# Attention scores issued a step ahead, maxima by pairs of banks, barriers replaced by semaphores, tile loop written out

### Which function is being tuned?

```python
x = x + tanh(g_xattn[0]) * xattn(layernorm(x), ctx, Wq, Wkv, Wo)
x = x + tanh(g_ffn[0]) * ffn(layernorm(x), gate_w, w1, w2)
# the same again for layer 1

# xattn: 16 heads of 8 numbers
attn = softmax(einsum('bqhd,bkhd->bhqk', Q, K) * SCALE)
O = einsum('bhqk,bkhd->bqhd', attn, V) @ Wo.T

# ffn: the two best of 8 experts for every token, 512 hidden
top_p, top_i = top_k(softmax(x @ gate_w), 2)
out = sum over the two of weight * (gelu(x @ w1[e]) @ w2[e])
```

### What does the change do?

The scores of groups 2 and 3 for the maxima are issued at the end of the step before, and those of groups 0 and 1 at the start of the step. DVE takes the maxima of two banks in one reduction, which needs all banks in one tensor and the score columns in another order. The two unread products that ended each step go, as do most of those in the first two steps of layer 1. The expert indices are written straight into the scattered row as integers, which takes out a cast, and a row grows from 131 to 137 words; the subtraction for the weights is made once at the end. The drains and the shared semaphore are replaced by waits for what each engine needs. The hardware loop over tiles is written out. One normalisation on ACT moves ahead in its step.

```diff
-ROW = D + 3
+ROW = D + 1 + 8
...
 def pipeline(eng, n, lead, deep, step):
-    trips = (n - lead) // UN
-    for s in range(lead):
-        step(Step(s))
-    with eng.Fori(0, trips) as i:
-        for u in range(UN):
-            step(Step(lead + u, i))
-    for s in range(lead + trips * UN, n + deep):
+    for s in range(n + deep):
         step(Step(s))
...
-            sp.wait_ge(phase, 8)
+            for r in range(UN):
+                sp.wait_ge(s_os[0][r], 16 * len(range(r, NT, UN)))
...
                 def warm_up(s):
-                    if s < 2:
-                        unread(bank[2][:, :], 4)
+                    if s == 0:
+                        unread(bank[2][:, :], 2)
...
+                def upper_scores(b):
                     S["qe"].wait(pe, b)
...
+                    S["mx"].wait(pe, b.back(1))
+                    scores_for_max(b, (2, 3))
+
+                def lower_scores(b):
                     S["ex"].wait(pe, b.back(1), 2)
-                    for g in range(G):
-                        rows32 = slice(32 * g, 32 * g + 32)
-                        mm(bank[g][:, 0:W], q_s[b.slot(2)][rows32, :],
-                           kz[rows32, b.c, :, :].rearrange("p c (j k) -> p (c j) k", j=G)[:, :, 0:KC]).then_inc(S["sc"].sem, 1)
+                    scores_for_max(b, (0, 1))
 
                 def scores(b):
-                    S["mx"].wait(pe, b, 2)
+                    S["mx"].wait(pe, b)
...
                     if live(b2):
-                        scores_for_max(b2)
+                        if b2.c == 0:
+                            upper_scores(b2)
+                        lower_scores(b2)
...
-                    if live(b2):
-                        unread(bank[2][:, :], 2)
+                    if live(b1) and b1.c > 0:
+                        upper_scores(b1)
...
+                unread(bank[2 if l == 0 else 4][:, :], 12)
+                hear(pe, f"tiles{l}")
                 if l == 0:
-                    hear(pe, "kza1_1")
-                unread(bank[4][:, :], 12)
-                end_phase(pe)
-                pe.wait_ge(phase, 4 + 8 * l)
+                    for g in range(3):
+                        hear(pe, f"kza1_{g}")
+                else:
+                    pe.wait_ge(w_copied, 2 * E)
                 pipeline(pe, NT, 8, 2, experts(l))
...
+                    if live(s) and s.c == 1:
+                        normed(s)
...
-                    for g in range(G):
-                        S["sc"].wait(dve, b, g + 1)
-                        dve.tensor_reduce(mx[r][:, G * g:G * g + G],
-                                          bank[g][:, 0:W].rearrange("p (c j k) -> p j c k", c=NC, j=G),
-                                          AX.XY, ALU.max).then_inc(S["mx"].sem, 1)
+                    for n, g in enumerate((2, 0)):
+                        S["sc"].wait(dve, b, 2 * n + 2)
+                        two = banks[:, 512 * g:512 * (g + 2)].rearrange("p (i w) -> p i w", i=2)[:, :, 0:W]
+                        dve.tensor_reduce(mx[r][:, G * g:G * (g + 2)].rearrange("p (i j) -> p i j", i=2),
+                                          two.rearrange("p i (j k) -> p i j k", j=G), AX.X, ALU.max)\
+                            .then_inc(S["mx"].sem, 1)
...
-                    dve.tensor_copy(two, topi[:, :, 0:2]).then_inc(f3.sem, 1)
...
-                    dve.tensor_tensor(gap[:, b.c - 1:b.c + 1], top[:, :, 1], top[:, :, 0], ALU.subtract).then_inc(f3.sem, 1)
...
+            def gate_gaps(l):
+                link(dve.tensor_tensor(gap[:, :], top[:, :, 1], top[:, :, 0], ALU.subtract))
+                tell(dve, f"gap{l}")
```

More of the change, by code:

```diff
@@ L179, in build @@
         lg = sb("lg", [P, 2, E])
-        top = sb("top", [P, 2, 8])
-        topi = sb("topi", [P, 2, 8], U32)
+        top = sb("top", [P, B, 8])
         oh = sb("oh", [P, 4, E])
@@ L273, in build @@
         r_col = sb("r_col", [P, NT], I32)
-        bank = [ctx.enter_context(nc.psum_tensor(f"bank{i}", [P, 512], F32)) for i in range(8)]
+        banks = ctx.enter_context(nc.psum_tensor("banks", [P, 8 * 512], F32))
+        bank = [banks[:, 512 * i:512 * (i + 1)] for i in range(8)]
         xg_dram = nc.dram_tensor("xg_rows", [E * REGION, ROW], F32, kind="Internal").ap()
@@ L281, in build @@
               ("x0", "x1", "x2", "x3", "ctx", "w0", "g0", "w1", "wa1", "wa2", "wb1", "wb2", "bias")}
-        phase = sem("phase")
         const = sem("const")
@@ L285, in build @@
         told = {k: sem("m_" + k) for k in
-                ("wide", "ident", "rows", "keep", "less", "consts", "tg", "wT", "w", "mask", "ones", "woT", "woS", "late", "gate1", "gate1S",
+                ("wide", "ident", "rows", "keep", "less", "consts", "tg", "wT", "w", "mask", "ones", "woT", "woS", "late", "gate1", "gate1S", "cols",
                  "k0_0a", "k0_0d") + tuple(f"{k}{g}" for k in ("ctxT", "ctxS") for g in range(3)) + tuple(
                     f"{k}{l}_{g}" for l in range(2) for k, n in (("k", 3), ("kzd", 3), ("kza", 3))
-                    for g in range(n)) + tuple(f"{k}{l}" for l in range(2) for k in ("count", "tiles", "gexp"))}
+                    for g in range(n)) + tuple(f"{k}{l}" for l in range(2) for k in ("count", "tiles", "gap", "gexp"))}
         def tell(eng, name):
@@ L309, in linker @@
             return link
-        ONE = dict(cmb=2, ln1=2, xn=1, t1=1, c1=1, q=1, qe=1, sc=4, mx=4, mp=2, mt=1, mtc=1, st=4, ex=4,
+        ONE = dict(cmb=2, ln1=2, xn=1, t1=1, c1=1, q=1, qe=1, sc=4, mx=2, mp=2, mt=1, mtc=1, st=4, ex=4,
                    pv=2, rc=2, wo=1, x2=1,
                    xt=1, xtc=1, id=3, wc=1, m1=1, act=FC, m2=1, oc=1)
-        PAIR = dict(rs1=4, f1=4, rs2=2, f2=2, t2=1, c2=1, lg=1, f3=9, rk=1, f4=3, cu=2)
+        PAIR = dict(rs1=4, f1=4, rs2=2, f2=2, t2=1, c2=1, lg=1, f3=7, rk=1, f4=3, cu=2)
         both = {k: sem(f"s_{k}") for k in ONE | PAIR}
@@ L338, in build @@
         block = ctx.enter_context(nc.Block())
-        def end_phase(eng):
-            eng.drain().then_inc(phase, 1)
         def apart(eng):
@@ L672, in _ @@
                 tail()
-                end_phase(pool)
-                pool.wait_ge(phase, 4 + 8 * l)
                 scatter_tiles(l)
-                if l == 0:
-                    end_phase(pool)
-                    pool.wait_ge(phase, 8)
             def finish(b):
@@ L791, in score_bank, with scores_for_max @@
                     return bank[(4, 5, 0, 1)[g]]
-                def scores_for_max(b):
+                def scores_for_max(b, groups):
+                    for g in groups:
+                        rows32 = slice(32 * g, 32 * g + 32)
+                        mm(bank[g][:, 0:W], q_s[b.slot(2)][rows32, :],
+                           kz[rows32, b.c, :, :].rearrange("p c (j k) -> p j c k", j=G)[:, :, :, 0:KC]).then_inc(S["sc"].sem, 1)
+                def upper_scores(b):
                     S["qe"].wait(pe, b)
@@ L897, in ranks @@
                 def ranks(b, s):
-                    S["f3"].wait(pe, b, 8)
+                    S["f3"].wait(pe, b, 7)
                     S["cu"].wait(pe, b.back(2))
@@ L1024, in step @@
                         S["oc"].wait(pe, t2.back(2))
+                        if l == 0 and t2.c == 0:
+                            pe.wait_ge(v_kept, B + 4)
                         bk, e2 = bank[5 + t2.slot(2)], expert_of(t2)
@@ L1047, in _ @@
                         vals(1, b, bank[3 + b // 4][:, b % 4 * NC * G * HD:])
-                    end_phase(pe)
-                    unread(bank[0][:, :], 30)
-                    pe.wait_ge(phase, 8)
+                    S["oc"].wait(pe, Step(NT - 1))
+                    unread(bank[0][:, :], 42)
         @block.scalar
@@ L1104, in exps, with normed @@
                         .then_inc(S["ex"].sem, 1)
+                def normed(s):
+                    S["rs1"].wait(act, Step(s.c | 1))
+                    S["t1"].wait(act, s.back(2))
+                    r = s.slot(2)
+                    act.activation(xn[r][:, :], x[:, seq(s)], ACT.Identity, scale=rstd[:, 1, r:r + 1],
+                                   bias=rstd[:, 3, r:r + 1]).then_inc(S["xn"].sem, 1)
                 def copied(b, o):
@@ L1122, in step @@
                         ins.then_inc(S["qe"].sem, 1)
[L1123 to L1128, removed]
+                    if live(s) and s.c != 1:
+                        normed(s)
                     if live(b2):
@@ L1164, in tail @@
                             turn(g)
-                    S["f3"].wait(act, LAST)
+                    hear(act, f"gap{l}")
                     say(act.activation(gexp[:, :], gap[:, :], ACT.Exp), f"gexp{l}")
@@ L1200, in _ @@
                 tail()
-                end_phase(act)
-                act.wait_ge(phase, 4 + 8 * l)
+                if l == 1:
+                    hear(act, "cols")
+                    hear(act, "gate1S")
                 pipeline(act, NT, 8, 1, experts(l))
-                if l == 0:
-                    end_phase(act)
-                    act.wait_ge(phase, 8)
```

(31 more changed lines are left out.)

### Where does the old version spend its time?

How to read it: one execution, slowest core, us unless ns; L and a number is a source line. 1 busy time by engine, 2 the same in 40 slices (tenths; PEclk the granted TensorE clock), 3 DMA queues, 4 the chain that set the end, 5 groups by cost and what they waited for, 6 DMA issues and landing times.

```text
span 481.5 us, 17026 instructions
## 1 busy us (share of the span) xinstructions
PE 392.5 (81%) x5380; PEld 307.2 (64%) x5416; DVE 334.6 (69%) x1259; ACT 213.5 (44%) x608; POOL 233.4 (48%) x370
## 2 busy tenths in 40 slices
PE   8699999998749999999489988898849999998000
PEld 4356666665529999996146665565738999998000
DVE  4568888888665666667349899988763666666592
ACT  3445444443614444440144544454434666666022
POOL 7213356658723455453203347776751444445266
PEclk9789999999668999999669999999886999999555
DMA  6967000001111222220300001001311222221611
GB/s 188 304 183 233 3 15 25 26 25 37 52 45 48 68 68 70 66 67 26 85 14 23 25 24 37 24 26 31 88 48 39 72 65 66 66 62 49 172 46 54
DMA packets 38674, 32.08 MB, mean 67 GB/s; under 512 B 6984, under 2 KB 32245, under 8 KB 38613
## 3 DMA queue, kind: packets, MB, share of 16 engines
q1 hardware_dynamic: 34069, 21.86, 16.8%
q0 software_dynamic: 4544, 9.41, 6.1%
HBM read 20.26 MB, written 10.99 MB: 65 GB/s over the span
## 4 chain that ended last, share of the span: by engine, by line
PE 50%; DVE 18%; POOL 11%; issue 10%; DMA 4%; ACT 3%; POOLq 1%; ACTq 1%; SPq 0%; DVEq 0%
PE bank L707 45%; DVE mx L1332 7%; POOL xg_rows L584 5%; PE bank L710 5%; DVE room L1400 2%; DVE x L1317 1%; DMA o_rows<-room,ids 1%; ACT room L1190 1%; POOLq L341 1%; POOL wa L684 1%; DVE mxp L1341 1%; DMA xg_rows<-xfa,slots 1%; ACTq L1187 1%; DMA room<-xg_rows 1%; DVE stats L1300 1%
## 5 line engine op out<-in xcount | busy, mean ns | idle before, releaser
L657 POOL DMA_INDIRECT o_rows<-room,ids x78 | 77.2, 989 | 99.8 <-DVE room L1565 49.3
L707 PE MATMUL bank<-room 128*128 128x128 f32 x624 | 87.4, 285 | 2.5 <-ACT room L1190 2.0
L707 PE MATMUL bank<-wa,room 128*128 x624 | 84.3, 279 | 0.2 <-ACT room L1185 0.2
L707 PEld LDWEIGHTS bank<-room 128*128 128x128 f32 x624 | 79.3, 199 | 5.6 <-ACT room L1190 3.2
L707 PEld LDWEIGHTS bank<-wa,room 128*128 128x128 f32 x624 | 77.5, 195 | 0.8 <-issue 0.7
L584 POOL DMA_INDIRECT xg_rows<-xfa,slots x64 | 64.4, 1007 | 19.9 <-issue 19.6
L1332 DVE TENSOR_REDUCE mx<-bank 128x4 f32<-128x324 f32 x128 | 54.3, 487 | 22.8 <-PE bank L707 22.3
L1103 ACT ACTIVATE room<-bank 128x384 f32<-128x384 f32 x128 | 52.4, 496 | 26.1 <-PE bank L707 26.1
L1539 DVE COPY room<-wa 128x512 f32 x78 | 33.3, 427 | 42.9 <-issue 33.3
L1058 ACT ACTIVATE room<-bank 128x128 f32<-128x128 f32 (+1 forms) x110 | 31.1, 282 | 63.8 <-PE bank L710 63.8
L1190 ACT ACTIVATE room<-bank,b_cols 128x128 f32<-128x128 f32 x156 | 44.5, 368 | 29.4 <-PE bank L707 29.0
(11 more groups left out here) (192 smaller groups left out, 667.6 us busy)
## 6 DMA issues: line engine op xcount, KB each, us to landing
room<-xg_rows SPq DMA_DIRECT2D x78, 65.5 KB, 1.8
wa<-in_L_ffn_w SPq DMA_DIRECT2D x1, 2048.0 KB, 10.3
wb<-in_L_ffn_W SPq DMA_DIRECT2D x1, 2048.0 KB, 16.8
ob<-o_rows SPq DMA_DIRECT2D x32, 64.0 KB, 1.9
wb<-o_rows SPq DMA_DIRECT2D x6, 256.0 KB, 4.6
o_rows<-room,ids POOLq DMA_INDIRECT x78, 2.3
x<-in_x SPq DMA_DIRECT2D x4, 256.0 KB, 4.7
xg_rows<-xfa,slots POOLq DMA_INDIRECT x64
```

The source lines that it names most:

```text
L657: pool.indirect_dma_start(out=o_dram[l], in_=o_sb[t.slot(UN)][:, :], in_offset=None, out_offset=bass.IndirectOffsetOnAxis(ap=ids[t.slot(UN ...
L707: return pe.matmul(out_, lhsT, rhs, start=start, stop=stop)
```

### What were the times without the change?

| what | before |
|---|---|
| median of 3 runs | 483.57 us |
| lowest, highest | 480.08, 483.91 us |
| the profiled execution | 483.31 us |
| span of its profile | 481.5 us |
| mean granted clock of PE | 0.901 |
| PE busy | 392.5 us (81%) |
| DVE busy | 334.6 us (69%) |
| POOL busy | 233.4 us (48%) |
| ACT busy | 213.5 us (44%) |
| chain that ended last | PE 50%, DVE 18%, POOL 11%, issue 10%, DMA 4% |

### What was expected?

Both attention halves were taken to run near the limit of PE and DVE at once. The terms 8 + 9 - 4 + 2 + 2 = 17 us less gave 467 us, range 457 to 478.

### Faster or slower?

Change in run time: -3.6%.

The changed kernel takes 465.0 us (median of 4, 463.29 to 467.02) against 482.98 us for the kernel before in the same runs: ratio 0.9639, 95% interval 0.9582 to 0.9697, about 18 us less.

What follows compares the result with a forecast made beforehand.

Steps and rivals of the forecast that it cites:

- 0.5 a step, 8 us for 16: Layer 0's attention steps: dropping the unread pair, fewer reduction starts and less handover trouble save 0.5 us a step, 8 us.
- the 0.4 that I had for it: Layer 0's attention steps: the two unread products lie on the chain and cost an estimated 0.4 us a step.
- about 0.6 us, 9 us for 16: Layer 1's attention steps, set by DVE: reductions, cast, subtraction and a gap save about 0.6 us a step, 9 us.
- the 0.34 us gap inside the reductions: Layer 1's steps: a 0.34 us gap on DVE inside the reductions, counted among the savings of each step.
- I take back 4 us: End of each attention half: POOL comes close to its limit with its scatters, and its tail costs 4 us.
- "2 us" for the barrier ahead of layer 1: Between the layers: a 3.26 us POOL drain goes, but DVE is still at its own work, so 2 us come.
- About 2 us, an estimate without a row: Tile loop of the expert halves: writing it out gives about 2 us.
- The way to the other side: Attention steps: without unread products PE loses full clock, kernel about 495 us; chance 0.05 of slower by over 1%.

### Why was the prediction right, and where it was off?

The prediction said 467 us, with 457 to 478, by five terms that sum to 17 us; 465.0 us came, 18 less than before. That it came so close was in part luck: of the two largest terms, 8 and 9 us for the steps of the two layers, 4.8 and 2.9 came, and what was missing there came at the handover between the layers (5.8 for 2), in the tile loops (4.4 for 2) and in the tails (1.1 lost for 4).

**What the gain is made of.** No single part carries it. The largest that was isolated, and the only one whose effect on the time is clear of the scatter, is the removal of the two unread products that ended each attention step: taken out of the kernel before, and nothing else, they bring 481.7 to 476.8 us (ratio 0.99, interval 0.9863 to 0.9937). Of the stages that hold the pair only layer 0's steps gained: the last 12 go from 72.20 to 68.31 us. The tile loop written out is next: with the hardware loop back the changed kernel takes 467.8 us (the intervals overlap), and the two expert halves 2.9 us more. Layer 1's steps are 2.9 us shorter, which fits less work on DVE, though no run put that work back. The handover between the layers, from the last tile of layer 0 to the first maxima of layer 1, is 5.8 us shorter in the profiles. Runs returned 4.0 of it there, mostly by the fillers around it and hardly by the barrier, and none of these runs is clearly slower as a kernel.

**Layer 0's steps, "0.5 a step, 8 us for 16": the mechanism was right, the sum too large.** The last 12 steps gave 5.1 us, 0.43 a step; putting the pair back in the changed kernel returned 5.0 of them, and taking it out of the kernel before gave 3.9. So the pair is worth 0.3 to 0.4 us a step, near the 0.4 that I had for it, and the reductions and the rest at most 0.1 on top. Over all 15 steps it was 4.8 us, since the first three gained nothing.

**Layer 1's steps, "about 0.6 us, 9 us for 16": this is the step that failed; 2.9 us came.** The largest of its terms, the 0.34 us gap inside the reductions, was none. It was read from the chain of waits of the kernel before:

```profile
290.87 0.14 DVE gap L1375
291.01 0.34 issue
291.35 1.30 DVE mx L1332 x3
```

Its timeline has all four reductions at this place, as one row that begins ahead of that "issue" and in which DVE is never idle:

```profile
290.94 1.69 DVE L1332 TENSOR_REDUCE mx<-bank 128x4 f32<-128x324 f32 x4
```

So the first reduction runs while the chain says "issue": the chain follows an instruction only up to the moment at which the next one on the engine is released, and here puts the rest of it down to "issue". After the change the chain shows 0.67 us of "issue" between 0.07 and 0.83 us of two reductions that fill 1.56 us. The reductions saved 0.13 us (1.70 to 1.57), not 0.2, as one takes 0.8 us and not 0.75. With half of the cast and half of the subtraction, 0.16 us, that is 0.29 us a step, and 0.2 came (2.9 us in 15 steps). The terms as written add up to 0.7 us a step, not 0.6, so the miss is by more than the 9 us show. The pair was rightly given no part here: with it back, layer 1's steps took 86.04 us, without it 86.65, and its steps 6 to 12 are alike to 0.05 us. It costs 0.3 us only in each of the last three.

**The early scores.** The two scores issued a step ahead had no term of their own, and are worth none: with all scores back in the step the kernel takes 463.5 us and the steps 86.2 and 86.4 us, as against 86.3 and 86.7.

**"I take back 4 us" for POOL's tail: 1.1 us came.** The tails, from the last maxima to the first tile, grew by 0.5 and 0.7 us. POOL, busy for some 20 of 30 us before, was busy for 22.5 of 30 in layer 0's steps after the change, so it had room for steps of 5.6 us.

**"2 us" for the barrier ahead of layer 1: 5.8 us came in that stretch, and the barrier is the smallest part of it.** With the barriers alone put back, the loads are held for 3.3 us, the handover is 0.55 us longer, within its scatter, and the time is no longer (464.2 us). DVE was still at its own work when the loads began, as the prediction had it, and then waited 2.05 us for them in the kernel before, which it no longer does after the change. That gain is half lost again, which was not seen: the changed kernel's longer filler holds PE until 227.4 us, 1.2 us after the first normalised rows are ready. What was missed outright is what stood behind the barrier. Before, PE stood for 5.97 us ahead of the first transpose of layer 1, its granted clock went to half (0.50 in 235 to 239 us), and eight unread products and the first scores lay on the path at that clock: 7.0 us from the transpose to the first reduction, and 2.5 after. The change fills the standstill (42 products for 30) and takes six of the eight away. What each of the two is worth was not told apart by a run. As an estimate, six products at the 0.22 us that they take at full clock (26 in 5.77 us) are 1.3 of the 4.5 us. The old fillers put back cost 2.3 us of the handover in the profile, and together with the barriers 2.9, though neither shows in the times, which spread by 3 to 7 us. The normalisation on ACT, moved ahead of the copy of the queries, returned 1.1 us, no more than the scatter, and 1.8 us stay open. The half clock after a standstill agrees with the Trainium skill ("TensorE: Matmul & The Clock Gate", Part 1), which says that "the default state is throttled, and activity releases the throttle".

**"About 2 us, an estimate without a row" for the loop: 4.4 us in the two expert halves, 2.9 of which come back with the loop.** The rows were there to be read: in layer 1 of the kernel before, every fourth tile in the loop took 2.42 to 2.57 us where the others took 1.90, and PE waited 2.0 us in all for ACT's activations. With the hardware loop put back in the changed kernel it waits 1.8 us in 7 times; written out, 0.2 once. The Trainium skill ("Advanced Engine Details and Errata", Control Flow Timing) has a compare-and-branch at about 108 ns, which as an estimate would be 0.8 us for seven trips; layer 1's expert half was 2.5 us longer, so the measurement decides that a trip costs more than a branch here. The remaining 1.5 us lie mostly in the first four tiles of each half (0.7 and 1.0 us) and were not isolated; the halves differ by about 1 us between profiles of the same loop.

**The way to the other side**, that PE loses its full clock without the unread products and a few steps at half clock cost more than is saved, has a small truth. In the windows of the steps under way the clock was 1.00 in both layers. But in the second step of each layer, where it is still rising, it was 1.00 with the pair put back and 0.75 and 0.74 without, and that step took 6.13 and 5.23 us with the pair and 7.78 and 7.62 without. All eight profiles without the pair have a clock under 1.00 in layer 0's second step (0.75 to 0.94, 6.6 to 7.8 us), and both with it have 1.00 (6.1 and 6.2 us). Layer 0's first step, at half clock, is 0.9 us longer with the pair put back (6.97 for 6.11), so that over three steps there 0.6 us are left of it, no more than such steps differ between profiles; in layer 1 it is 1.8 us, which is more. In the times the pair is worth 4.9 us when taken out of the kernel before and 2.2 when put back in the changed one, with overlapping intervals.

### What carries over to other kernels?

Products that only keep the clock up belong where PE would otherwise stand still, and should end when its next input is ready. Inside a step whose chain goes through PE they cost nearly their full length (0.3 to 0.4 us a step for a pair here), in a step that waits for another engine nothing, and where the clock is still rising they can pay. A piece of "issue" in the chain between two instructions of one engine is idle time only if the timeline shows the engine idle; if it does not, an instruction ran there. A barrier's drain on the chain is worth what is left once the next engine's own work and fillers are counted, and a hardware loop is priced by comparing the tile at a trip's edge with the tiles inside it.

### What did the runs show that was not expected?

The price of a trip of the hardware loop showed at a handover between engines: in layer 1 the PE tile at the edge of a trip took 2.4 to 2.6 us for 1.90 before the change, and 2.3 to 2.5 with the loop put back, for the most part waiting up to 0.4 us for ACT. In layer 0, with one activation a tile in place of four, such a tile took 2.05 to 2.2 us with the loop put back. Barriers that held the loads by 3.3 us left the kernel's time where it was (464.2 against 465.0 us). And a reduction over 648 numbers a partition took 0.8 us where one over 324 took 0.43, so that pairing banks saves only 0.13 us in four.
